# One block for the first four heads' scores, and the last maxima but one moved up to the last scores, in a fused adapter and transformer kernel

## The chip, the cores and the metric

The kernel runs on one core of a Trainium2 chip. What is measured is the device time of one execution in microseconds (us). Before the change it is 332.83 us, the median of 3 runs (332.78 to 332.97). For such a kernel the engines matter in this way: TensorE (PE in the profile, its weight loads PEld) multiplies matrices and writes to PSUM, which has eight banks; ScalarE (ACT) does exponentials, GELU and copies; VectorE (DVE) does maxima, subtractions and statistics; GpSimd (POOL) does some elementwise work; SyncE (SP) issues the transfers. The engines run side by side and wait for one another by semaphores.

## The reference, cut to what matters

Eight sequences (B = 8) of 256 tokens with 256 features pass an adapter whose weights are generated per sequence, and then one transformer block with 16 heads of width 16:

```python
down = relu(einsum('bld,bnd->bln', x, Wd_b) + bd)
x = x + einsum('bln,bdn->bld', down, Wu_b) + bu
h = layernorm(x) * g1 + b1
q, k, v = split(h @ W_qkv.T + b_qkv, 3)           # 16 heads of 16
attn = softmax(einsum('bhqd,bhkd->bhqk', q, k) / sqrt(16))
x = x + (einsum('bhqk,bhkd->bhqd', attn, v) @ W_o.T + b_o) * a1
h = layernorm(x) * g2 + b2
x = x + (gelu_tanh(h @ W_f1.T + b_f1) @ W_f2.T + b_f2) * a2
```

The result is float32. The large products are made of three products each, with a high and a low part of either factor (`three`, line 967).

## The kernel before, in words

**Stages.** The first third of the time goes to stages that generate the adapter weights and compute the adapter, the first normalisation and q, k and v for six of the sequences. After that comes the main loop, `for i in range(B)`, with one pass for each sequence i. The change touches the passes with i from 2 to 7. One such pass holds four kinds of work for three sequences at once: the attention of sequence i, the row maxima of sequence i + 1, the first half of the MLP of sequence a = i - 1, and the rest of the second half of the MLP of sequence c = i - 2.

**Order.** Nothing is scheduled by a program: each engine's instructions stand in the order in which the code is written, and TensorE's are in the loop at the end of the file. Every wait is written out (`wait_ge`). An engine that waits does nothing that stands behind the wait.

**Heads and pairs.** Heads are handled in pairs. For a pair, `score_pair(i, n)` (line 1146, its matmuls on L1155) computes the transposed scores of heads n and n + 1, each into a bank of its own. The two heads use the two row halves of the array; the profile writes this tiling as 64\*128. ScalarE then takes the exponential of each head (L655) from its bank into `probs`. `max_pair(b, n)` (L1131) computes untransposed scores of the next sequence with the same tiling, and VectorE reduces each head to its row maximum (L792), 128x512 elements at once. `values(i, s, t)` (L1173) multiplies the probabilities of group s, four heads, by v; this uses four column strips of the array, 128\*32. All other matmuls here have the full array, 128\*128: `mlp_in`, `mlp_out` and `project_o` (all through L972) and the transposes (L1005, L1012, L1183, L1140).

**A pass on TensorE, before.** Scores 0, `mlp_out` tile 4 of c (6 matmuls), scores 2, `mlp_out` tile 5, the transposes of h2 of sequence a (L1012), scores 4 with maxima 0, `mlp_out` tile 6, scores 6 with maxima 2, values group 0, and so on with maxima always four heads behind the scores, to scores 14 with maxima 10, values group 2, maxima 12, values group 3, maxima 14. Then come tiles of `mlp_in` of a with the transposes of the attention output (`o_transpose`, L1183), of the maxima (`negmax_transpose`, L1140) and of the divided output (`o_back`, L1005) between them, then `project_o` and `mlp_out` tiles 0 to 3 of a.

**Banks.** Scores use banks 0, 1, 2 (`S_BANKS`) in turn, maxima use 3, 4, 5 (`M_BANKS`) in turn. The first MLP product uses bank 7 for its first two tiles and then `M_BANKS[m % 3]` (`f1_bank`). A semaphore says when a bank may be written again: `exp_done` counts exponentials, `sm_read` row maxima, `gelu_done` GELUs.

**ScalarE in a pass.** 16 exponentials, with the high part of h2T (`h2T_high`, L498) after the fourth and a copy of the attention output (`copy_o`, L554) after the twelfth and after the last. Then the table for GELU is loaded (L566), and GELUs (L571), high parts (L580), the copy of the transposed maxima (`copy_negmax`, L550) and the high part of oT (L506) follow. `o_back` on TensorE waits for that copy of the maxima (`negmaxT_ready`) and for VectorE's division (`o_ready`).

Of the kernel before, what the change touches and what calls it, by code (L numbers as in the profile page):

```python
# [7 lines left out]
ACT = mybir.ActivationFunctionType  # L8
AX = mybir.AxisListType

B = 8
P = 256
# [3 lines left out]
NH, DH = 16, 16  # L16
# [11 lines left out]
G, NE, RT, ROWS, PP, SET = 2, 4, 2, 64, 4, 4  # L28
# [4 lines left out]
LAG = 4  # L33
# [28 lines left out]
S_BANKS = (0, 1, 2)  # L62
M_BANKS = (3, 4, 5)
VAL, ACC = 6, 7
# [4 lines left out]
def build(nc, x_tok, x_feat, cols_in, hbd_in, ident_in, base_in, small_w, wc_in, wqkv_in, wf1_in, wdelta_in,  # L69
          wf2_in, wo_in, rows_in, bcrow_in, out):  # L70
    ctx = ExitStack()
    with ctx:
        def sb(name, shape, dt=FP32):
            return ctx.enter_context(nc.sbuf_tensor(name, shape, dt))

        def at(name, shape, offset, dt=FP32):
            return nc.alloc_sbuf_tensor_at(name, shape, dt, offset=offset)
# [11 lines left out]
        def slot_at(i):  # L89
            return ring_at + i * CHUNK * 4  # L90
        q_stack = [at(f"q_stack{i}", [128, NE, G, P], slot_at(i), F32R) for i in range(2)]
        k_stack = [at(f"k_stack{i}", [128, NE, G, P], slot_at(2 + i), F32R) for i in range(2)]
        probs = [at(f"probs{i}", [128, PP, TT, P], slot_at(4 + i)) for i in range(2)]
# [58 lines left out]
        negmax = sb("negmax", [128, TT, NH])  # L152
# [13 lines left out]
        PS = ctx.enter_context(nc.psum_tensor("PS", [128, 8, 512], FP32))  # L166

        def bank(n):
            return PS[:, n, :]

        def bank2(n):
            return PS[:, n, :].rearrange("p (t n) -> p t n", t=TT)
# [55 lines left out]
        def down_bank(b):  # L228

            return B_Q if b == 1 else B_DN  # L230

        def f1_bank(c, m):

            return (S_BANKS[1] if c == B - 1 else ACC) if m == 0 else M_BANKS[m % 3]

        def out_bank(c, t):

# [242 lines left out]
        def _(act):  # L480
# [84 lines left out]
            def table(func):  # L565
                act.activation(scrap[:, 1:2], scrap[:, 0:1], func)  # L566
# [78 lines left out]
            for i in range(B):  # L645
                for n in range(NH):
                    s, j = n // PP, n % PP
                    act.wait_ge(st_done, 8 * i + n // 2 + 1)
                    if i == 0 and n == 0:
                        act.wait_ge(down_done, B)  # L650
                    if i == 0 and n == PP:
                        act.wait_ge(qk_saved[0], 16 * (FRONTS // 2))
                    if s >= 2 and j == 0:
                        act.wait_ge(pv_done, SET * i + s - 1)
                    act.activation(probs[s % 2][:, j].rearrange("p t q -> p (t q)"), bank(S_BANKS[n % 3]), ACT.Exp,  # L655
                                   scale=DH ** -0.5).then_inc(exp_done, 1)
                    if i >= 1 and n == (5 if i == 1 else 3):
                        h2T_high(i - 1)
                    if n == 11:
                        copy_o(i, 0)  # L660
                    if i == 0 and n == 3:
                        act.wait_ge(h1tr_done, B)
                        act.wait_ge(v_done, B - 2)
                        high_of(h1T[1][0], (B_H1, B_DN), B - 1, M_G1, M_B1, 2).then_inc(h1T_hi, 1)
                    if i == 0 and n == 5:
                        k_high(B - 2, ACC)
                    if i == 0 and n >= 9 and n % 2 == 1:
                        weights_high(wf2, wf2_f, ld_wf2, (n - 9) // 2, 4)
                    if i == 0 and n == 13:
                        copy_v(B - 2, ACC)  # L670
                    if i == 1 and n == 3:
                        copy_v(B - 1, ACC)
                copy_o(i, 1)
                c = i - 1
                if i == 0:
                    copy_negmax(1)
                    oT_high(0)
                    q_high(B - 1, ACC)
                    k_high(B - 1, M_BANKS[1])
                else:  # L680
# [12 lines left out]
                    if i + 1 < B:  # L693
                        oT_high(i)
                    gelu_high(c, 1)
                    for m in (2, 3):
                        gelu(c, m)
                        gelu_high(c, m)
                    if i + 1 < B:
                        table(ACT.Exp)  # L700
# [6 lines left out]
        def _(dve):  # L707
# [78 lines left out]
                    dve.wait_ge(h2T_lo, a)  # L786
                whole_of(h2T_f, banks, a, M_G2, M_B2, a + 3).then_inc(h2T_f_ready, 1)

            def row_max(b, n, banks=M_BANKS):
                g, e, r = place(n)  # L790
                dve.wait_ge(sm_done, 8 * b + n // 2 + 1)
                dve.tensor_reduce(negmax[:, :, r * NE * G + e * G + g], bank2(banks[n % len(banks)]),  # L792
                                  AX.X, ALU.max, negate=True).then_inc(sm_read, 1)

            def o_divided(i):
# [121 lines left out]
            for i in range(B):  # L917
                c = i - 1
# [47 lines left out]
        def _(pe):  # L966
# [137 lines left out]
                if t == TT - 1:  # L1104
                    m.then_inc(v_done, 1)

            def max_pair(b, n, banks=M_BANKS):
                if n == 0:
                    pe.wait_ge(stacked[b % 2], 16 * 6 * (b // 2 + 1))
                    if b >= 3:  # L1110
                        pe.wait_ge(gelu_done, 4 * (b - 2))
                if b == 0 and n == 0:
                    pe.wait_ge(dve_cond, 4)
                if b == 0 and n >= 4 and banks[0] == M_BANKS[0]:

                    pe.wait_ge(sm_read, n if n - 2 not in (2, 8) else n - 2)
                if b >= 1 and n >= 2:
                    pe.wait_ge(sm_read, NH * b + n - 1)
                if n == 2 and b == 1:
                    pe.wait_ge(h1T_hi, B)  # L1120
                    pe.wait_ge(h1T_f_ready, B)
                if n == 0 and b == 2:
                    pe.wait_ge(k_lo, B)
                if n == 2 and b >= 2:
                    pe.wait_ge(h2T_hi, b - 1)
                    pe.wait_ge(h2T_f_ready, b - 1)
                for t in range(TT):
                    for r in range(RT):
                        g, e, _ = place(n + r)
                        row = r * ROWS  # L1130
                        m = pe.matmul(PS[:, banks[(n + r) % len(banks)], t * P:(t + 1) * P],  # L1131
                                      q_stack[b % 2][row:row + MROW, e, g, t * 128:(t + 1) * 128],
                                      k_stack[b % 2][row:row + MROW, e, g, :], start=True, stop=True)
                m.then_inc(sm_done, 1)
# [11 lines left out]
                    pe.matmul(PS[:, at_, 0:P], wqkv[0][:, 0, 0:128], wqkv[0][:, 0, 0:P], start=True, stop=True)  # L1146

            def score_pair(i, n):
                if n >= 2:
                    pe.wait_ge(exp_done, NH * i + n - 1)  # L1150
                for t in range(TT):
                    for r in range(RT):
                        g, e, _ = place(n + r)
                        row = r * ROWS
                        m = pe.matmul(PS[:, S_BANKS[(n + r) % 3], t * P:(t + 1) * P],  # L1155
                                      k_stack[i % 2][row:row + MROW + 1, e, g, t * 128:(t + 1) * 128],
                                      q_stack[i % 2][row:row + MROW + 1, e, g, :], start=True, stop=True)
                m.then_inc(st_done, 1)
# [19 lines left out]

            def o_transpose(i):
                pe.wait_ge(o_copied, 2 * i + 2)  # L1180
                for t in range(TT):
                    for s in range(SET):
                        m = pe.transpose(PS[:, S_BANKS[t], s * 128:(s + 1) * 128], o_aug[:, s, t * 128:(t + 1) * 128],  # L1183
                                         ident[:, :])
                m.then_inc(otr_done, 1)
# [130 lines left out]
            for n in range(NCHUNK // 2):  # L1316
# [4 lines left out]
                if n == 0:  # L1321
                    pe.wait_ge(ld_small, 16)
                    for f in range(KT):
                        m = pe.matmul(PS[:, 4, f * B:(f + 1) * B], wt1[:, f * 128:(f + 1) * 128], cond_t,
                                      start=True, stop=True)
# [55 lines left out]
            for i in range(B):  # L1381
                a, c = i - 1, i - 2
                more = i + 1 < B
# [1 line left out]
                if i >= 1:  # L1385
                    pe.wait_ge(a1o_ready, i)
                for n in range(0, NH, RT):
                    score_pair(i, n)
                    if i == 1 and n in (2, 4):
                        keep_busy(M_BANKS[2], 6)  # L1390
                    if i == 1 and n == 4:
# [3 lines left out]
                        keep_busy(ACC, 8)  # L1395
                    if n >= LAG and more:
                        max_pair(i + 1, n - LAG)
                    if n in (6, 10, 14):
                        values(i, (n - 6) // 4, 0)
                        values(i, (n - 6) // 4, 1)  # L1400
# [20 lines left out]
                    if c >= 0 and n == 12:  # L1421
                        pe.wait_ge(a2y_ready, c + 1)
                        mlp_in(a, 0, 0)
                        mlp_in(a, 0, 1)
                if more:
                    max_pair(i + 1, NH - LAG)
                values(i, SET - 1, 0)
                values(i, SET - 1, 1)
# [113 lines left out]
```

## Time and profile before

| | |
|---|---|
| median of 3 runs | 332.83 us (332.78 to 332.97) |
| profiled execution | 334.56 us |
| its span, first to last instruction | 332.8 us |
| granted TensorE clock | full speed in all 40 slices |
| TensorE busy (PE) | 305.2 us, 92% of the span |
| weight loads (PEld) | 237.1 us, 71% |
| VectorE (DVE) busy | 207.7 us, 62% |
| ScalarE (ACT) busy | 207.2 us, 62% |
| GpSimd (POOL) busy | 109.5 us, 33% |

The engine rows of a trace give the start of a group of like instructions, its busy time, the engine, the line, output and inputs, and the count. Matmuls overlap: a full matmul is shown with 0.28 us or so, but the next one starts before it has ended. What a matmul costs is therefore read from start to start. Since the profiled execution has its own time, sums are made against it and then set beside the median.

### The profile page before, as it was taken

How to read it: one execution, taken by the hardware profiler on the slowest of the kernel's cores; microseconds unless marked ns; L12 is line 12 of the kernel's file. 1: busy time of each engine (PE TensorE's matmuls, PEld its weight loads, DVE VectorE, ACT ScalarE, POOL GpSimd, SP SyncE). 2: the span in 40 equal slices, each digit the busy share in tenths (PEclk: the TensorE clock that was granted, in tenths of full speed). 3: DMA queues.
4: the chain of work that ended last, by engine and by line, in shares of the span. 5: the costliest groups of instructions: out<-in, count | busy, mean ns of one | idle time of the engine just before them, and what ended most of it. 6: DMA issues, size and time to landing. Idle time of an engine off the chain costs nothing.

```text
span 332.8 us, 6669 instructions
## 1 busy us (share of the span) xinstructions
PE 305.2 (92%) x2644; PEld 237.1 (71%) x2644; DVE 207.7 (62%) x420; ACT 207.2 (62%) x416; POOL 109.5 (33%) x100
## 2 busy tenths in 40 slices
PE   0589879979999899999999999999999999999996
PEld 0133228968889668779769769868877977967995
DVE  0022216856998876787686686787777697721852
ACT  0132104557675964778769759768777786886560
POOL 5000625565352540750440440431233233143220
PEclk9999999999999999999999999999999999999999
DMA  7999999949856236333053044024123211001000
GB/s 268 426 425 422 420 390 406 390 184 301 310 215 207 112 96 210 145 98 97 2 151 105 2 114 138 7 69 140 49 65 101 92 26 41 2 19 49 1 33 32
DMA packets 17743, 52.89 MB, mean 159 GB/s; under 512 B 2080, under 2 KB 4768, under 8 KB 14256
## 3 DMA queue, kind: packets, MB, share of 16 engines
q1 hardware_dynamic: 17712, 52.46, 43.5%
q8 instruction: 21, 0.34, 0.4%
q14 instruction: 10, 0.08, 0.1%
HBM read 41.82 MB, written 10.50 MB: 157 GB/s over the span
## 4 chain that ended last, share of the span: by engine, by line
PE 75%; DMA 11%; ACT 6%; DVE 3%; issue 2%; SPq 1%; POOL 1%; DVEq 0%; ACTq 0%; POOLq 0%
PE PS L972 38%; PE PS L1173 9%; PE PS L1155 7%; DMA ring<-wdelta_in 6%; PE PS L1131 5%; PE PS L1275 3%; DMA wqkv_f<-wqkv_in 3%; DMA base<-base_in 2%; PE PS L1005 2%; ACT h2T_hi L498 2%; PE PS L1183 2%; PE PS L998 2%; PE PS L987 1%; ACT probs L655 1%; PE PS L1012 1%
## 5 line engine op out<-in xcount | busy, mean ns | idle before, releaser
L792 DVE TENSOR_REDUCE negmax<-PS 128x2 f32<-128x512 f32 x128 | 82.3, 685 | 15.2 <-PE PS L1131 12.6
L655 ACT ACTIVATE probs<-PS 128x512 f32<-128x512 f32 x128 | 69.5, 598 | 29.4 <-PE PS L1155 28.6
L373 POOL TENSOR_TENSOR rs<-ve,neghalf 128x2 f32<-128x2 f32 x16 | 13.8, 864 | 90.4 <-DVE ve L723 90.0
L972 PE MATMUL PS<-wf_hi,g_hi 128*128 128x256 f32 x128 | 38.8, 303 | 0.0
L972 PE MATMUL PS<-h2T_hi,wf_hi 128*128 128x256 f32 x124 | 38.1, 308 | 0.0
L1275 PE MATMUL PS<-ring,hbd 128*32 128x512 f32 x128 | 26.0, 690 | 12.7 <-DMA base<-base_in 11.3
L972 PE MATMUL PS<-wf_lo,g_hi 128*128 128x256 f32 x128 | 36.2, 283 | 0.0
L972 PE MATMUL PS<-wf_hi,g_lo 128*128 128x256 f32 x128 | 36.1, 282 | 0.0
L972 PE MATMUL PS<-h2T_lo,wf_hi 128*128 128x256 f32 x124 | 34.9, 282 | 0.0
L972 PE MATMUL PS<-h2T_hi,wf_lo 128*128 128x256 f32 x124 | 34.9, 281 | 0.0
L1173 PE MATMUL PS<-probs,v_all 128*32 128x256 f32 x512 | 34.3, 385 | 0.2 <-ACT probs L655 0.2
L1155 PE MATMUL PS<-q_stack,k_stack 64*128 64x256 f32 x256 | 32.1, 329 | 1.8 <-ACT probs L655 0.8
L1155 PEld LDWEIGHTS PS<-q_stack,k_stack 64*128 64x128 f32 x256 | 19.1, 184 | 15.3 <-ACT probs L655 10.1
L571 ACT ACTIVATE gelu_f<-PS,cols 128x256 f32<-128x256 f32 x64 | 26.4, 464 | 2.6 <-PE PS L1229 2.4
L1131 PE MATMUL PS<-k_stack,q_stack 63*128 63x256 f32 x256 | 27.6, 296 | 0.2
L709 DVE TENSOR_TENSOR g_lo<-gelu_f,g_hi 128x512 fp32r<-128x512 f32 x32 | 22.0, 687 | 8.7 <-ACT g_hi L580 8.7
L832 DVE SCALAR_TENSOR_TENSOR w_ad<-PS,base 128x512 f32<-128x512 f32 (+2 forms) x11 | 8.6, 815 | 29.5 <-PE PS L1284 26.3
L972 PEld LDWEIGHTS PS<-wf_hi,g_hi 128*128 128x128 f32 x128 | 24.3, 190 | 3.2
L1131 PEld LDWEIGHTS PS<-k_stack,q_stack 63*128 63x128 f32 x256 | 19.4, 186 | 8.5 <-DVE negmax L792 6.7
L972 PEld LDWEIGHTS PS<-h2T_hi,wf_hi 128*128 128x128 f32 x124 | 23.5, 190 | 2.6 <-DVE negmax L792 1.0
L972 PEld LDWEIGHTS PS<-wf_lo,g_hi 128*128 128x128 f32 x128 | 24.5, 191 | 0.0
L972 PEld LDWEIGHTS PS<-wf_hi,g_lo 128*128 128x128 f32 x128 | 24.5, 191 | 0.0
(140 smaller groups left out, 669.1 us busy)
## 6 DMA issues: line engine op xcount, KB each, us to landing
ring<-wdelta_in SPq DMA_DIRECT2D x15, 1024.0 KB, 17.1
qk_scr<-qk_parts SPq DMA_DIRECT2D x7, 1024.0 KB, 6.1
q_stack<-qk_scr SPq DMA_DIRECT2D x24, 256.0 KB, 3.3
k_stack<-qk_scr SPq DMA_DIRECT2D x24, 256.0 KB, 3.5
wf_f<-wf_in SPq DMA_DIRECT2D x2, 1024.0 KB, 13.1
a<-a_scr SPq DMA_DIRECT2D x8, 256.0 KB, 3.3
out<-X SPq DMA_DIRECT2D x7, 256.0 KB, 2.6
ring<-wdelta_in SPq DMA_DIRECT2D x2, 512.0 KB, 20.1
```

The costliest lines, as they stand in the source:

```text
L373: pool.tensor_tensor(rs[:, :], ve[:, :], neghalf[:, :], ALU.pow).then_inc(rs_ready, 1)
L498: last = act.activation(out_[:, f, :], PS[:, banks[f], 0:P], ACT.Identity, scale=mod[:, g + f, b:b + 1], bias=mod[:, beta + f, b:b + 1])
L571: last = act.activation(gelu_f[:, f, :], PS[:, f1_bank(c, m), f % 2 * P:(f % 2 + 1) * P], ACT.Gelu_apprx_tanh, bias=column(C_BF1 + f))
L655: act.activation(probs[s % 2][:, j].rearrange("p t q -> p (t q)"), bank(S_BANKS[n % 3]), ACT.Exp, scale=DH ** -0.5).then_inc(exp_done, 1)
L709: return dve.tensor_tensor(lo, x, hi.bitcast(FP32), ALU.subtract)
L792: dve.tensor_reduce(negmax[:, :, r * NE * G + e * G + g], bank2(banks[n % len(banks)]), AX.X, ALU.max, negate=True).then_inc(sm_read, 1)
L832: dve.scalar_tensor_tensor(w_ad[:, b0:b1, c0:c0 + nc_].rearrange("p b c -> p c b"), at_.rearrange("p (c b) -> p c b", b=B)[:, :, b0:b1], D ...
L972: m = pe.matmul(out_, lhs[a], rhs[c], start=first and i == 0 and a == c == 0, stop=last and i == n - 1 and a == 1, **kw)
L1131: m = pe.matmul(PS[:, banks[(n + r) % len(banks)], t * P:(t + 1) * P], q_stack[b % 2][row:row + MROW, e, g, t * 128:(t + 1) * 128], k_stac ...
L1155: m = pe.matmul(PS[:, S_BANKS[(n + r) % 3], t * P:(t + 1) * P], k_stack[i % 2][row:row + MROW + 1, e, g, t * 128:(t + 1) * 128], q_stack[i ...
L1173: m = pe.matmul(PS[32 * j:32 * j + 32, VAL, s % 2 * P:(s % 2 + 1) * P], v_all[:, i, t, c:c + 32], probs[s % 2][:, j, t, :], start=t == 0, ...
L1275: m = pe.matmul(PS[to:to + 32, b2 % 2, :], hbd[:, k, :], data[:, k, j, :], start=k == 0, stop=k == KH - 1)
```

## The change

Three things change, all in passes with i of 2 or more.

- Scores 2 are issued right behind scores 0. Heads 0 to 3 are then in banks 0, 1, 2 and 4 (`s_bank`), and head n from 4 on is in bank (n - 1) % 3. Scores 2 wait for the GELUs of the pass before in place of an exponential, and scores 4 wait for two exponentials in place of three. Maxima 0 (for sequences 3 and up) also wait for the fourth exponential, since one of their banks is bank 4.
- While there is a next sequence, maxima 12 are issued right behind maxima 10, and values groups 2 and 3 then follow each other. Head 13 of these maxima goes to a score bank, bank 0, and heads 14 and 15 to banks 4 and 5 (`max_bank`). Maxima 12 wait for ten reduced heads in place of eleven and for exponential 14. The first `o_transpose` matmul, which overwrites bank 0, also waits for 14 reduced heads.
- The second, third and fourth bank of the first MLP product are now banks 3, 4, 5 (`f1_bank`) for sequences c of 1 and up.

Pass 7 has no next sequence, so only the first of these moves anything there. Passes 0 and 1 stay as they were.

```diff
@@ -229,9 +229,24 @@
+        def s_bank(i, n):
+
+            if i < 2 or n < 3:
+                return S_BANKS[n % 3]
+            return M_BANKS[1] if n == 3 else S_BANKS[(n - 1) % 3]
+
         def f1_bank(c, m):
 
-            return (S_BANKS[1] if c == B - 1 else ACC) if m == 0 else M_BANKS[m % 3]
+            if m == 0:
+                return S_BANKS[1] if c == B - 1 else ACC
+            return M_BANKS[m % 3 if c == 0 else m - 1]
+
+        def max_bank(b, n):
+
+
+            if b < 3 or n < 13:
+                return M_BANKS[n % 3]
+            return s_bank(b - 1, 13) if n == 13 else M_BANKS[n - 13]
...
@@ -1104,18 +1119,24 @@
-            def max_pair(b, n, banks=M_BANKS):
+            def max_pair(b, n, banks=None):
                 if n == 0:
                     pe.wait_ge(stacked[b % 2], 16 * 6 * (b // 2 + 1))
                     if b >= 3:
                         pe.wait_ge(gelu_done, 4 * (b - 2))
+
+                        pe.wait_ge(exp_done, NH * (b - 1) + 4)
...
-                if b >= 1 and n >= 2:
+                if b >= 3 and n >= 12:
+                    pe.wait_ge(sm_read, NH * b + n - 2)
+                elif b >= 1 and n >= 2:
                     pe.wait_ge(sm_read, NH * b + n - 1)
+                if b >= 3 and n == 12:
+                    pe.wait_ge(exp_done, NH * (b - 1) + 14)
...
             def score_pair(i, n):
-                if n >= 2:
+                if i >= 2 and n == 2:
+                    pe.wait_ge(gelu_done, 4 * (i - 1))
+                elif i >= 2 and n == 4:
+                    pe.wait_ge(exp_done, NH * i + 2)
+                elif n >= 2:
                     pe.wait_ge(exp_done, NH * i + n - 1)
...
@@ -1178,6 +1203,9 @@
             def o_transpose(i):
                 pe.wait_ge(o_copied, 2 * i + 2)
+                if 2 <= i < B - 1:
+
+                    pe.wait_ge(sm_read, NH * (i + 1) + 14)
...
@@ -1385,7 +1413,10 @@
                 for n in range(0, NH, RT):
-                    score_pair(i, n)
+                    if i < 2 or n != 2:
+                        score_pair(i, n)
+                    if i >= 2 and n == 0:
+                        score_pair(i, 2)
...
                     if n >= LAG and more:
                         max_pair(i + 1, n - LAG)
+                    if n == NH - 2 and i >= 2 and more:
+                        max_pair(i + 1, NH - LAG)
...
-                if more:
+                if more and i < 2:
                     max_pair(i + 1, NH - LAG)
                 values(i, SET - 1, 0)
                 values(i, SET - 1, 1)
```

The start of pass 3 on TensorE, before. The rows on L1155 are scores (four matmuls a pair), those with wf are `mlp_out`:

```order
L1155 MATMUL PS<-q_stack_51,k_stack_53 128x256 [waits a1o_ready,m_stacked]
L1155 MATMUL PS<-q_stack_51,k_stack_53 128x256 x3
L972 MATMUL PS<-wf_hi,g_hi 128x256 [waits g_lo_done]
L972 MATMUL PS<-wf_lo,g_hi 128x256
L972 MATMUL PS<-wf_hi,g_lo 128x256
L972 MATMUL PS<-wf_hi,g_hi 128x256
L972 MATMUL PS<-wf_lo,g_hi 128x256
L972 MATMUL PS<-wf_hi,g_lo 128x256
L1155 MATMUL PS<-q_stack_51,k_stack_53 128x256 [waits exp_done]
L1155 MATMUL PS<-q_stack_51,k_stack_53 128x256 x3
```

The same place after the change, where L1180 is the score line and L987 the line of the three products:

```order
L1180 MATMUL PS<-q_stack_51,k_stack_53 128x256 [waits a1o_ready,m_stacked]
L1180 MATMUL PS<-q_stack_51,k_stack_53 128x256 x3
L1180 MATMUL PS<-q_stack_51,k_stack_53 128x256 [waits gelu_done]
L1180 MATMUL PS<-q_stack_51,k_stack_53 128x256 x3
L987 MATMUL PS<-wf_hi,g_hi 128x256 [waits g_lo_done]
```

The second score pair has moved ahead of six matmuls of the full array; all twelve now stand in one piece ahead of the transposes of h2.

The end of the attention in pass 3 on TensorE, before. L1155 is scores 14, L1131 are maxima 10, 12 and 14, L1173 are values groups 2 and 3:

```order
L1155 MATMUL PS<-q_stack_51,k_stack_53 128x256 [waits exp_done]
L1155 MATMUL PS<-q_stack_51,k_stack_53 128x256 x3
L1131 MATMUL PS<-k_stack_52,q_stack_50 128x256 [waits sm_read]
L1131 MATMUL PS<-k_stack_52,q_stack_50 128x256 x3
L1173 MATMUL PS<-probs_54,v_all 32x256 [waits o_copied,exp_done]
L1173 MATMUL PS<-probs_54,v_all 32x256 x7
L1131 MATMUL PS<-k_stack_52,q_stack_50 128x256 [waits sm_read]
L1131 MATMUL PS<-k_stack_52,q_stack_50 128x256 x3
L1173 MATMUL PS<-probs_55,v_all 32x256 [waits exp_done]
L1173 MATMUL PS<-probs_55,v_all 32x256 x7
L1131 MATMUL PS<-k_stack_52,q_stack_50 128x256 [waits sm_read]
L1131 MATMUL PS<-k_stack_52,q_stack_50 128x256 x3
```

The same place after the change, where L1152 are the maxima and L1198 the values:

```order
L1180 MATMUL PS<-q_stack_51,k_stack_53 128x256 [waits exp_done]
L1180 MATMUL PS<-q_stack_51,k_stack_53 128x256 x3
L1152 MATMUL PS<-k_stack_52,q_stack_50 128x256 [waits sm_read]
L1152 MATMUL PS<-k_stack_52,q_stack_50 128x256 x3
L1152 MATMUL PS<-k_stack_52,q_stack_50 128x256 [waits exp_done,sm_read]
L1152 MATMUL PS<-k_stack_52,q_stack_50 128x256 x3
L1198 MATMUL PS<-probs_54,v_all 32x256 [waits o_copied,exp_done]
L1198 MATMUL PS<-probs_54,v_all 32x256 x7
L1198 MATMUL PS<-probs_55,v_all 32x256 [waits exp_done]
L1198 MATMUL PS<-probs_55,v_all 32x256 x7
L1152 MATMUL PS<-k_stack_52,q_stack_50 128x256 [waits sm_read]
L1152 MATMUL PS<-k_stack_52,q_stack_50 128x256 x3
```

Maxima 12 have moved ahead of values group 2, so the two values groups follow each other. On the other engines no instruction moves; only banks change there.

## Rows read from the trace of the kernel before

**Rows 1.** Windows: sum; PE, PEld, DVE, ACT, POOL busy (count); clock, DMA, GB/s

```profile
210.38:236.68 26.30, 26.04 (x257) 21.24 (x256) 19.67 (x38) 20.18 (x39) 7.62 (x8) 1.00 0.26 82
```

**Rows 2.** Chain of waits, 209 to 237 us: start, duration, what

```profile
214.75 0.49 ACT probs L655
...
215.29 0.51 PE PS L1155 x4
...
229.54 0.11 issue
...
230.28 6.47 PE PS L972 x54
```

**Rows 3.** TensorE in order of time, start of pass 4: start, busy

```profile
210.38 0.50 PE L1155 MATMUL PS<-q_stack,k_stack 64*128 64x256 f32 x4
210.81 0.39 PE L972 MATMUL PS<-wf_hi,g_hi 128*128 128x256 f32 x1
...
211.72 0.50 PE L1155 MATMUL PS<-q_stack,k_stack 64*128 64x256 f32 x4
...
212.97 0.60 PE L1012 MATMUL PS<-ident,h 128*128 128x128 f32 x4
...
213.84 0.40 PE L1131 MATMUL PS<-k_stack,q_stack 63*128 63x256 f32 x4
```

**Rows 4.** ScalarE there; in brackets its idle time before, and the releaser

```profile
210.92 1.09 ACT L655 ACTIVATE probs<-PS 128x512 f32<-128x512 f32 x2 [1.25 <-PE PS L1155]
212.26 1.09 ACT L655 ACTIVATE probs<-PS 128x512 f32<-128x512 f32 x2 [0.25 <-PE PS L1155]
213.61 1.15 ACT L498 ACTIVATE h2T_hi<-PS,mod 128x256 fp32r<-128x256 f32 x2 [0.26 <-PE PS L1012]
```

**Rows 5.** VectorE there, the last step to h2

```profile
211.49 0.74 DVE L732 TENSOR_SCALAR h<-X,mv,rs 128x256 f32<-128x256 f32 x2 [0.59 <-POOL rs L373]
```

**Rows 6.** TensorE in order of time, end of the attention of pass 4

```profile
222.50 0.50 PE L1155 MATMUL PS<-q_stack,k_stack 64*128 64x256 f32 x4
222.84 0.40 PE L1131 MATMUL PS<-k_stack,q_stack 63*128 63x256 f32 x4
223.17 1.07 PE L1173 MATMUL PS<-probs,v_all 128*32 128x256 f32 x16
224.17 0.50 PE L1131 MATMUL PS<-k_stack,q_stack 63*128 63x256 f32 x4
224.60 1.07 PE L1173 MATMUL PS<-probs,v_all 128*32 128x256 f32 x16
225.60 0.50 PE L1131 MATMUL PS<-k_stack,q_stack 63*128 63x256 f32 x4
226.06 0.38 PE L972 MATMUL PS<-h2T_hi,wf_hi 128*128 128x256 f32 x1
...
229.65 0.63 PE L1005 MATMUL PS<-ident,o_tok 128*128 128x128 f32 x4
```

**Rows 7.** ScalarE from there to the copy of the maxima

```profile
223.05 1.09 ACT L655 ACTIVATE probs<-PS 128x512 f32<-128x512 f32 x2 [1.12 <-PE PS L1155]
225.74 0.60 ACT L554 ACTIVATE o_aug<-PS 128x512 f32<-128x512 f32 x1 [1.60 <-PE PS L1173]
...
229.15 0.36 ACT L550 ACTIVATE negmaxT<-PS 16x256 fp32r<-16x256 f32 x1
```

**Rows 8.** VectorE's reductions of heads 10 to 15, in narrow stretches of pass 4

```profile
223.28 1.29 DVE L792 TENSOR_REDUCE negmax<-PS 128x2 f32<-128x512 f32 x2 [0.99 <-PE PS L1131]
...
224.71 1.29 DVE L792 TENSOR_REDUCE negmax<-PS 128x2 f32<-128x512 f32 x2
...
226.15 1.29 DVE L792 TENSOR_REDUCE negmax<-PS 128x2 f32<-128x512 f32 x2
```

**Rows 9.** TensorE in pass 7, where values groups 2 and 3 are already neighbours

```profile
300.45 0.50 PE L1155 MATMUL PS<-q_stack,k_stack 64*128 64x256 f32 x4
...
302.13 1.07 PE L1173 MATMUL PS<-probs,v_all 128*32 128x256 f32 x16 [0.18 <-ACT probs L655]
```

More of the change, by code:

```diff
@@ L654, in _ @@
                         act.wait_ge(pv_done, SET * i + s - 1)
-                    act.activation(probs[s % 2][:, j].rearrange("p t q -> p (t q)"), bank(S_BANKS[n % 3]), ACT.Exp,
+                    act.activation(probs[s % 2][:, j].rearrange("p t q -> p (t q)"), bank(s_bank(i, n)), ACT.Exp,
                                    scale=DH ** -0.5).then_inc(exp_done, 1)
@@ L787, in h2T_whole, with row_max @@
                 whole_of(h2T_f, banks, a, M_G2, M_B2, a + 3).then_inc(h2T_f_ready, 1)
-            def row_max(b, n, banks=M_BANKS):
+            def row_max(b, n, banks=None):
                 g, e, r = place(n)
                 dve.wait_ge(sm_done, 8 * b + n // 2 + 1)
-                dve.tensor_reduce(negmax[:, :, r * NE * G + e * G + g], bank2(banks[n % len(banks)]),
+                dve.tensor_reduce(negmax[:, :, r * NE * G + e * G + g], bank2(banks[n % len(banks)] if banks else max_bank(b, n)),
                                   AX.X, ALU.max, negate=True).then_inc(sm_read, 1)
@@ L1111, in max_pair @@
                         pe.wait_ge(gelu_done, 4 * (b - 2))
+                        pe.wait_ge(exp_done, NH * (b - 1) + 4)
                 if b == 0 and n == 0:
                     pe.wait_ge(dve_cond, 4)
-                if b == 0 and n >= 4 and banks[0] == M_BANKS[0]:
+                if b == 0 and n >= 4 and banks == M_BANKS[:2]:
                     pe.wait_ge(sm_read, n if n - 2 not in (2, 8) else n - 2)
-                if b >= 1 and n >= 2:
+                if b >= 3 and n >= 12:
+                    pe.wait_ge(sm_read, NH * b + n - 2)
+                elif b >= 1 and n >= 2:
                     pe.wait_ge(sm_read, NH * b + n - 1)
+                if b >= 3 and n == 12:
+                    pe.wait_ge(exp_done, NH * (b - 1) + 14)
                 if n == 2 and b == 1:
@@ L1130, in max_pair @@
                         row = r * ROWS
-                        m = pe.matmul(PS[:, banks[(n + r) % len(banks)], t * P:(t + 1) * P],
+                        m = pe.matmul(PS[:, banks[(n + r) % len(banks)] if banks else max_bank(b, n + r), t * P:(t + 1) * P],
                                       q_stack[b % 2][row:row + MROW, e, g, t * 128:(t + 1) * 128],
@@ L1154, in score_pair @@
                         row = r * ROWS
-                        m = pe.matmul(PS[:, S_BANKS[(n + r) % 3], t * P:(t + 1) * P],
+                        m = pe.matmul(PS[:, s_bank(i, n + r), t * P:(t + 1) * P],
                                       k_stack[i % 2][row:row + MROW + 1, e, g, t * 128:(t + 1) * 128],
```

## The prediction

> **What bounds the kernel now.** I read the windows of one pass first: from score to score a pass takes 26.30 us, and TensorE is busy for 26.04 of them at a granted clock of 1.00, against 19.67 for VectorE and 20.18 for ScalarE [rows 1]. So TensorE sets the pass, either by its own work or by short waits. Then the chain of waits: it stays on TensorE except in two places. Behind the transposes of h2 it goes through ScalarE's high part of h2T and one exponential to scores 6 [rows 2], and ahead of `o_back` 0.11 us stand as issue, with the row after it at 230.28 [rows 2]. Last the order of time, from start to start, since it is there that the cost of a change of tiling is seen.
>
> A full matmul costs 6.47 / 54 = 0.12 us in a run of its kind [rows 2]. A pair of scores followed by maxima of the same tiling costs 222.84 - 222.50 = 0.34; maxima behind them, ahead of values, 223.17 - 222.84 = 0.33 [rows 6]. A pair that stands alone costs more: scores 210.81 - 210.38 = 0.43 [rows 3], maxima 224.60 - 224.17 = 0.43 [rows 6]. And six full matmuls with scores ahead and the transposes behind take 212.97 - 211.72 - 0.43 = 0.82, which is 6 x 0.12 + 0.10; with scores behind too, 211.72 - 210.81 = 0.91 [rows 3]. So a lone pair between full matmuls pays 0.09 on its way in, 0.09 on itself and 0.10 on the way out.
>
> **Part 1, scores 2 behind scores 0** (passes 2 to 7, six times). From scores 0 to the transposes of h2 it now takes 212.97 - 210.38 = 2.59 us [rows 3]. Afterwards: 0.34 (scores 0, same tiling next) + 0.43 (scores 2) + 12 x 0.12 + 0.10 (twelve full matmuls) = 2.31. The transposes start 0.28 us earlier, at 212.69 in pass 4's times. Is anything else late then?
> - Scores 2 wait for the GELUs. ScalarE did them before the table load and has been idle for 1.25 us at 210.92 [rows 4]: no wait at 210.72.
> - The transposes need h2. VectorE ends it at 211.49 + 0.74 = 212.23 [rows 5], 0.46 before 212.69.
> - ScalarE's four exponentials now come without the gap of 0.25: 210.92 + 2 x 1.09 = 213.10 or less [rows 4]. The transposes' results come at 213.61 - 0.28 = 213.33, so h2T still waits for TensorE, not for ScalarE.
> - The new wait of maxima 0 for exponential 3: maxima 0 stand at 213.84 - 0.28 = 213.56 [rows 3], and the exponential has ended at 213.10. Behind that wait stand `mlp_out` tile 6 and scores 6, which the whole chain goes through; the margin is 0.4 us.
>
> Since h2T and exponential 4, which release scores 6, start from the transposes, that stretch moves by 0.28 as well, and so does all that TensorE paces. I take 0.28 in each pass: 6 x 0.28 = 1.68 us.
>
> **Part 2, maxima 12 behind maxima 10** (passes 2 to 6, five times). From 222.50 on, the present order is scores 0.34, maxima 0.33, values 1.00, maxima 0.43, values 1.00 (224.60 to 225.60), maxima 0.46 (225.60 to 226.06) [rows 6]. Afterwards: scores 0.34, maxima 0.34, maxima 0.33, values X, values 1.00, maxima. What values cost with values behind them (X) no row shows: in pass 7, where they are neighbours, the second group waits for its exponential (0.18 idle) [rows 9]. Bounds: it costs no more than now, 1.00. From below, one group's matmul starts span about 0.69 us (1.07 busy less 0.38 for the last one), and one more step of 0.69 / 15 gives 0.74. I take 0.91, less by the 0.09 that scores save when their neighbour has the same tiling, which is the nearest row. Values 3 then start at 222.50 + 0.34 + 0.34 + 0.33 + 0.91 = 224.42, in place of 224.60: about 0.19 earlier, with 0.10 and 0.36 as ends. The exponentials of heads 14 and 15 end at 223.05 + 1.09 = 224.14 [rows 7], so they don't hold it.
>
> Two things follow from values 3, and both have to move for TensorE to gain.
> - The first `mlp_in` behind maxima 14 waits for 14 reductions. VectorE does heads 10 and 11 from 223.28 to 224.57, then stands still until 224.71, because maxima 12 have only just been made [rows 8]. Made 0.6 us earlier, they let it go on: two starts are 0.61 apart (1.29 - 0.68), so heads 12 and 13 start at 224.50 and 225.11 and end at 225.79, in place of 224.71 + 1.29 = 226.00. TensorE is ready at 224.42 + 1.00 + 0.43 = 225.85. Either way `mlp_in` starts near 225.86, 0.20 before 226.06.
> - ScalarE copies the output when values 3 end; it had been idle for 1.60 us [rows 7]. From there its work is without a gap to the copy of the maxima, 229.15 + 0.36 = 229.51, and `o_back` starts behind it at 229.65 [rows 6, 7]. As values 3 end 0.19 earlier, the copy does too, and TensorE also arrives earlier by 0.20. `o_back` moves by 0.19.
>
> The extra wait of `o_transpose` for 14 reductions is already met: the `mlp_in` ahead of it waits for the same 14. Maxima 12 wait for ten reductions, met since VectorE had idled 0.99 us before 223.28 [rows 8]. Part 2 gives 5 x 0.19 = 0.95 us, with 5 x 0.10 = 0.50 and 5 x 0.36 = 1.80 as ends.
>
> **Sum.** 1.68 + 0.95 = 2.63 us. The profiled execution took 334.56 us with a span of 332.8, so 331.93 for it; it is 1.73 above the median, which then goes from 332.83 to 330.20. The likeliest case's own range is 329.35 (1.68 + 1.80) to 330.65 (1.68 + 0.50).
>
> **A rule weighed.** The rows show that a lone pair costs 0.09 + 0.09 + 0.10 us beside full matmuls [rows 3]. The Trainium skill's page TensorEngine Tiling (Array Packing), Key Properties, says that a change of tiling mode drains TensorE, while tiles of one mode work independently. By that rule two values groups next to each other would have no drain between them at all, which is the first rival below; that the changes of tiling cost something here, 0.28 us a block, the trace agrees.
>
> **Rivals.**
> - *Values behind values cost only the next step, X = 0.74.* For it: the sixteen matmuls of a group start 0.046 us apart on the mean, and the rest of the 1.00 may all be the way out. Against: nothing in the trace shows values at 0.74. Values 3 would be ready at 224.25 and exponential 15 is there by about 224.20. ScalarE's chain then moves by 0.36; `mlp_in` still waits for VectorE's 225.79, but TensorE has slack ahead of `o_back`, so it moves by 0.36. Time: 332.83 - 1.68 - 1.80 = 329.35. Chance 0.2.
> - *Part 1 is swallowed on the way to h2T.* If h2 itself or ScalarE holds the transposes or h2T where they are now, the 0.28 is spent in a longer wait at scores 6, and only part 2 is left: 332.83 - 0.95 = 331.88. Against: margins of 0.46 and 0.23 us [rows 4, 5]. Chance 0.11.
> - *The change saves no change of tiling worth having.* Scores behind scores, or values behind values, may cost what a lone block costs: the saving of 0.09 is seen only between scores and maxima. Then both parts give nothing, 332.8. Chance 0.10.
> - *Slower: maxima 0 wait for exponential 3.* Heads 0 to 3 are now released by one run of ScalarE. If exponentials 2 and 3 are held up, TensorE stands at maxima 0 with tile 6 and scores 6 behind. It begins to cost at a delay of 0.4 us and makes the kernel slower from 0.4 + 0.28 + 0.19 = 0.87 us on. For a delay as long as the longest idle time there, 1.25 us [rows 4], it is 1.25 - 0.87 = 0.38 us in each of five passes, 332.83 + 1.9 = 334.7. Against: these exponentials follow each other at 0.55 us in every row. With other mishaps of this sign, chance 0.05.
>
> **How the numbers follow.** Forecast 0.54, the rivals 0.20, 0.11, 0.10, 0.05. What a measurement of this kernel can tell from no change is 0.2%, 0.67 us. The forecast, the first and the second rival are faster by more than that: 0.85. No change 0.10, slower 0.05. The range from 329.0 to 332.0 holds the first three and leaves out the last two; its ends are the first rival's time and the second's with a little for what lies between runs.
>
> **What would show it.** In the profile after: scores 0 to the transposes of h2 2.31 us; scores 6 still released by an exponential that follows h2T; maxima 0 without an idle time ahead of them; values 3 about 1.92 us behind scores 14 (2.10 now); heads 10 to 13 reduced without a gap; the `mlp_in` behind maxima 14 3.36 us behind scores 14 (3.56 now); `o_back` 6.96 us behind scores 14 (7.15 now); passes 2 to 6 of 25.83 us in place of 26.30. The prediction is wrong if scores 2 cost more than 0.43 next to scores 0, if `o_back` waits for something that does not move, or if a pass shortens in one place and the chain crosses to VectorE or ScalarE in another.

## The result and the profile after

The changed kernel takes 328.94 us, the median of 4 runs (328.73 to 329.71), against 332.87 us for the kernel before (4 runs). The ratio is 0.9884 with a 95% interval of 0.9868 to 0.9900. That is 3.9 us less where 2.6 were forecast; 328.94 is 0.06 us under the lower end of the stated range.

The profiled execution took 328.73 us with a span of 326.9, 5.9 us less than the span before. Not all of that is the change: pass 2 begins at 155.87 us in this trace and at 157.78 in the one before, and nothing ahead of it was changed. From pass 2 on the two traces are alike apart from the change, and the passes are what should be compared. Pass 4 by windows:

```profile
207.04:232.63 25.59, 25.38 (x255) 21.15 (x255) 19.58 (x38) 20.07 (x39) 7.61 (x7) 1.00 0.27 85
```

It is 25.59 us, against 26.30 [rows 1]. TensorE's busy time falls by 0.66 us although the change removes no matmul, and TensorE still sets the pass. Over the whole loop, scores 0 of passes 2 and 7 and the transposes of h2 of pass 7, before:

```profile
157.78 0.50 PE L1155 MATMUL PS<-q_stack,k_stack 64*128 64x256 f32 x4
...
289.27 0.50 PE L1155 MATMUL PS<-q_stack,k_stack 64*128 64x256 f32 x4
...
291.87 0.60 PE L1012 MATMUL PS<-ident,h 128*128 128x128 f32 x4
```

The same after:

```profile
155.87 0.74 PE L1180 MATMUL PS<-q_stack,k_stack 64*128 64x256 f32 x8
...
283.79 0.74 PE L1180 MATMUL PS<-q_stack,k_stack 64*128 64x256 f32 x8
...
286.00 0.60 PE L1027 MATMUL PS<-ident,h 128*128 128x128 f32 x4
```

Passes 2 to 6 go from 289.27 - 157.78 = 131.49 us to 283.79 - 155.87 = 127.92 us: 3.57 us. Pass 7 gives 0.39 more, since its transposes of h2 come 286.00 - 283.79 = 2.21 us behind its scores 0 in place of 291.87 - 289.27 = 2.60. Together that is 3.96 us, near the measured 3.93.

TensorE in order of time, the start of pass 4, which answers to [rows 3], and the end of its attention, which answers to [rows 6]; start, busy, line, count. L1180 are scores, L1152 maxima, L1198 values, L1027 the transposes of h2, L1020 those of the divided output:

```profile
207.04 0.74 PE L1180 MATMUL PS<-q_stack,k_stack 64*128 64x256 f32 x8
207.71 0.39 PE L987 MATMUL PS<-wf_hi,g_hi 128*128 128x256 f32 x1
...
209.25 0.60 PE L1027 MATMUL PS<-ident,h 128*128 128x128 f32 x4
209.78 0.50 PE L1180 MATMUL PS<-q_stack,k_stack 64*128 64x256 f32 x4
210.12 0.40 PE L1152 MATMUL PS<-k_stack,q_stack 63*128 63x256 f32 x4
...
211.57 0.51 PE L1180 MATMUL PS<-q_stack,k_stack 64*128 64x256 f32 x4
...
218.78 0.50 PE L1180 MATMUL PS<-q_stack,k_stack 64*128 64x256 f32 x4
219.13 0.64 PE L1152 MATMUL PS<-k_stack,q_stack 63*128 63x256 f32 x8
219.69 1.93 PE L1198 MATMUL PS<-probs,v_all 128*32 128x256 f32 x32
221.56 0.51 PE L1152 MATMUL PS<-k_stack,q_stack 63*128 63x256 f32 x4
222.11 0.39 PE L987 MATMUL PS<-h2T_hi,wf_hi 128*128 128x256 f32 x1
...
225.60 0.63 PE L1020 MATMUL PS<-ident,o_tok 128*128 128x128 f32 x4
```

Both score pairs together take 207.71 - 207.04 = 0.67 us. The step to the transposes of h2 is 209.25 - 207.04 = 2.21 us, where it was 2.59. From scores 14 to the matmuls of the MLP it is 222.11 - 218.78 = 3.33 (3.56 before), and to the transposes of the divided output 225.60 - 218.78 = 6.82 (7.15 before). So a pass saves 0.38 at its start and 0.33 at its end. Between the two parts nothing moved: 211.57 - 209.25 = 2.32 and 218.78 - 211.57 = 7.21, as before.

ScalarE at the same two places, which answers to [rows 4, 7]:

```profile
207.59 2.07 ACT L670 ACTIVATE probs<-PS 128x512 f32<-128x512 f32 x4 [1.24 <-PE PS L1180]
209.89 1.15 ACT L513 ACTIVATE h2T_hi<-PS,mod 128x256 fp32r<-128x256 f32 x2 [0.23 <-PE PS L1027]
...
219.33 1.09 ACT L670 ACTIVATE probs<-PS 128x512 f32<-128x512 f32 x2 [1.12 <-PE PS L1180]
...
221.69 0.60 ACT L569 ACTIVATE o_aug<-PS 128x512 f32<-128x512 f32 x1 [1.28 <-PE PS L1198]
...
225.10 0.36 ACT L565 ACTIVATE negmaxT<-PS 16x256 fp32r<-16x256 f32 x1
```

The four exponentials are one run and end at 209.66; maxima 0, which now wait for the fourth, start at 210.12, without an idle time in front of them. h2T still waits for TensorE (0.23 idle). The output's copy starts 221.69 - 218.78 = 2.91 us behind scores 14, against 3.24, and the copy of the maxima ends at 225.46.

VectorE's maxima 10 to 15, which answer to [rows 8]:

```profile
219.57 3.83 DVE L807 TENSOR_REDUCE negmax<-PS 128x2 f32<-128x512 f32 x6 [1.00 <-PE PS L1152]
```

The chain of waits at the end of the attention has a new member. Start, duration, what:

```profile
219.29 0.26 PE PS L1152 x4
219.54 0.02 issue
219.57 2.50 DVE negmax L807 x4
222.06 0.04 issue
222.11 0.97 PE PS L987 x6
```

The six reductions take 3.83 us without a gap, where they had 4.16 with two. Four of them now stand on the chain itself: TensorE is done with maxima 14 before the fourteenth head is reduced and waits for it.

### The profile page after: what moved, and what is told of

It is laid out like the page before. It is cut to its first block, busy times and chain, and to the rows that moved or that the text cites. A ratio compares the mean times of both kernels' runs of the same rounds, so it can differ in the third digit from the quotient of the medians.

```text
span 326.9 us, 6679 instructions
## 1 busy us (share of the span) xinstructions
PE 301.2 (92%) x2644; PEld 235.9 (72%) x2644; DVE 207.2 (63%) x420; ACT 206.3 (63%) x416; POOL 109.4 (33%) x100
## 4 chain that ended last, share of the span: by engine, by line
PE 71%; DMA 11%; DVE 7%; ACT 6%; issue 2%; SPq 1%; POOL 1%; DVEq 0%; ACTq 0%; POOLq 0%
PE PS L987 39%; PE PS L1180 7%; PE PS L1198 6%; DMA ring<-wdelta_in 6%; DVE negmax L807 4%; PE PS L1152 4%; PE PS L1303 3%; DMA wqkv_f<-wqkv_in 3%; PE PS L1020 2%; DMA base<-base_in 2%; ACT h2T_hi L513 2%; PE PS L1211 2%; PE PS L1013 2%; PE PS L1002 1%; ACT probs L670 1%
## 5 line engine op out<-in xcount | busy, mean ns | idle before, releaser
L987 PE MATMUL PS<-h2T_hi,wf_hi 128*128 128x256 f32 x124 | 38.1, 308 | 0.2
L987 PE MATMUL PS<-wf_hi,g_hi 128*128 128x256 f32 x128 | 38.2, 298 | 0.0
L987 PE MATMUL PS<-wf_lo,g_hi 128*128 128x256 f32 x128 | 36.2, 283 | 0.0
L987 PE MATMUL PS<-wf_hi,g_lo 128*128 128x256 f32 x128 | 36.1, 282 | 0.0
L987 PE MATMUL PS<-h2T_lo,wf_hi 128*128 128x256 f32 x124 | 34.9, 282 | 0.0
L987 PE MATMUL PS<-h2T_hi,wf_lo 128*128 128x256 f32 x124 | 34.9, 281 | 0.0
L1198 PE MATMUL PS<-probs,v_all 128*32 128x256 f32 x512 | 33.2, 384 | 0.2 <-ACT probs L670 0.2
L1180 PE MATMUL PS<-q_stack,k_stack 64*128 64x256 f32 x256 | 30.5, 324 | 1.9 <-ACT probs L670 1.1
L1180 PEld LDWEIGHTS PS<-q_stack,k_stack 64*128 64x128 f32 x256 | 18.7, 184 | 14.5 <-ACT probs L670 10.1
L1152 PE MATMUL PS<-k_stack,q_stack 63*128 63x256 f32 x256 | 26.3, 292 | 0.2
L987 PEld LDWEIGHTS PS<-wf_hi,g_hi 128*128 128x128 f32 x128 | 24.4, 191 | 2.4
L987 PEld LDWEIGHTS PS<-h2T_hi,wf_hi 128*128 128x128 f32 x124 | 23.5, 190 | 3.0 <-DVE negmax L807 1.4
L987 PEld LDWEIGHTS PS<-wf_lo,g_hi 128*128 128x128 f32 x128 | 24.5, 191 | 0.0
L987 PEld LDWEIGHTS PS<-wf_hi,g_lo 128*128 128x128 f32 x128 | 24.5, 191 | 0.0
L1152 PEld LDWEIGHTS PS<-k_stack,q_stack 63*128 63x128 f32 x256 | 19.1, 186 | 6.4 <-DVE negmax L807 4.6
```

Source lines behind the costliest of these rows:

```text
L987: m = pe.matmul(out_, lhs[a], rhs[c], start=first and i == 0 and a == c == 0, stop=last and i == n - 1 and a == 1, **kw)
L1152: m = pe.matmul(PS[:, banks[(n + r) % len(banks)] if banks else max_bank(b, n + r), t * P:(t + 1) * P], q_stack[b % 2][row:row + MROW, e, ...
L1180: m = pe.matmul(PS[:, s_bank(i, n + r), t * P:(t + 1) * P], k_stack[i % 2][row:row + MROW + 1, e, g, t * 128:(t + 1) * 128], q_stack[i % 2 ...
L1198: m = pe.matmul(PS[32 * j:32 * j + 32, VAL, s % 2 * P:(s % 2 + 1) * P], v_all[:, i, t, c:c + 32], probs[s % 2][:, j, t, :], start=t == 0, ...
```

## The experiments

The kernels were timed in two groups of four, each group on one chip. In the first group, the two parts alone, the maxima on 64 rows and the relaxed wait, the kernel before took 333.01 us; in the second, the other four, 333.00 us.

**Each part alone.** The first kernel has the block of scores at the start of the pass and nothing else of the change; the second has the move of maxima 12 with its banks and nothing else. The waits and banks that belong to the other part are put back as well; the cuts below show the main lines.

```diff
 e1, against the changed kernel
...
-            return s_bank(b - 1, 13) if n == 13 else M_BANKS[n - 13]
+            return M_BANKS[n % 3]
...
-                    if n == NH - 2 and i >= 2 and more:
-                        max_pair(i + 1, NH - LAG)
...
-                if more and i < 2:
+                if more:
                     max_pair(i + 1, NH - LAG)
```

> Part 1 alone: scores 2 behind scores 0 with heads 0 to 3 in banks 0, 1, 2, 4; maxima 12 stay behind values group 2 and all banks of maxima and of the MLP stay as before. Theory A (each part gives what its own stretch shows in the changed kernel): the stretch from scores 0 to the transposes of h2 is 2.21 us instead of 2.59, which is 0.38 us in each of six passes, 2.3 us, so about 330.6 us. Rival B (the gain of the change comes mainly from the end of the attention, the start is swallowed by the wait of scores 6 for its exponential): no more than 0.6 us, 332.2 us or above.

```diff
 e2, against the changed kernel
...
-            return M_BANKS[1] if n == 3 else S_BANKS[(n - 1) % 3]
+            return S_BANKS[n % 3]
...
-                    if i < 2 or n != 2:
-                        score_pair(i, n)
-                    if i >= 2 and n == 0:
-                        score_pair(i, 2)
+                    score_pair(i, n)
```

> Part 2 alone: maxima 12 behind maxima 10, head 13 in the bank of score head 13 (bank 1), values groups 2 and 3 neighbours; the scores keep their order and banks. Theory A: from scores 14 to the transposes of the divided output 6.82 us instead of 7.15, 0.33 us in each of five passes, 1.65 us, so about 331.2 us. Rival B: more than 2.5 us, 330.3 or below. If the two parts help each other beyond their sum, e1 and e2 together fall short of 3.9 us.

Measured: 330.71 us for the first (ratio 0.9928, interval 0.9911 to 0.9944) and 331.21 us for the second (0.9949, 0.9934 to 0.9964). Against 333.01 these are 2.30 and 1.80 us, near the 2.28 and 1.65 expected from six times 0.38 and five times 0.33; together 4.1, against 3.9 to 4.0 for the whole. The traces say it pass by pass. With part 1 alone, scores 0, the transposes of h2 and the next scores 0:

```profile
208.31 0.74 PE L1174 MATMUL PS<-q_stack,k_stack 64*128 64x256 f32 x8
...
210.52 0.60 PE L1025 MATMUL PS<-ident,h 128*128 128x128 f32 x4
...
234.23 0.74 PE L1174 MATMUL PS<-q_stack,k_stack 64*128 64x256 f32 x8
```

With part 2 alone, scores 14, the transposes of the divided output and the next scores 0:

```profile
220.09 0.50 PE L1172 MATMUL PS<-q_stack,k_stack 64*128 64x256 f32 x4
...
226.91 0.63 PE L1018 MATMUL PS<-ident,o_tok 128*128 128x128 f32 x4
...
233.94 0.50 PE L1172 MATMUL PS<-q_stack,k_stack 64*128 64x256 f32 x4
```

With part 1 the stretch takes 210.52 - 208.31 = 2.21 us and the pass 234.23 - 208.31 = 25.92, which is 0.38 less than 26.30. With part 2 the stretch takes 226.91 - 220.09 = 6.82 us and the pass, from scores 0 at 207.98, 25.96: 0.34 less. Theory A holds for both: the parts add up, and each gives what its own stretch shows. Both rivals B fall.

**Are 64 rows and 63 rows different tilings?** After the result I knew that scores with scores cost less than I had taken, and the profile writes scores as 64\*128 and maxima as 63\*128. So the 0.34 us from scores to maxima might hold a change of tiling. The cut leaves out the transfer that clears the 64th row.

```diff
...
-                                      q_stack[b % 2][row:row + MROW, e, g, t * 128:(t + 1) * 128],
-                                      k_stack[b % 2][row:row + MROW, e, g, :], start=True, stop=True)
+                                      q_stack[b % 2][row:row + MROW + 1, e, g, t * 128:(t + 1) * 128],
+                                      k_stack[b % 2][row:row + MROW + 1, e, g, :], start=True, stop=True)
```

> The changed kernel with the maxima's matmuls on 64 rows of the stacks in place of 63, as the scores have; the 64th row, which holds the maxima of an earlier sequence, is cleared by one small transfer for each sequence. Theory C (scores followed by maxima cost 0.34 us and like followed by like 0.24 because 64 and 63 rows are different tilings to TensorE): each step from scores to maxima falls to about 0.24; some 0.1 us at five places of each of the passes 2 to 6 shows in the time (the one in front of scores 6 is covered by the wait for the exponential), so 2.5 us or a little more with passes 0 and 1: about 326 us. Rival D (the 0.10 us are the price of another stack, of swapped operands or of the wait for VectorE, not of the row count): step stays at 0.34, time within 0.3 us of the changed kernel, 328.9 us.

Measured: 328.98 us (ratio 0.9876), the changed kernel's time. TensorE in order of time:

```profile
209.97 0.50 PE L1190 MATMUL PS<-q_stack,k_stack 64*128 64x256 f32 x4
210.31 0.40 PE L1162 MATMUL PS<-k_stack,q_stack 64*128 64x256 f32 x4
210.64 0.39 PE L997 MATMUL PS<-wf_hi,g_hi 128*128 128x256 f32 x1
```

The maxima (L1162) now have 64\*128, and the step from scores to them is still 210.31 - 209.97 = 0.34. Theory C falls. Rival D had the step and the time right, but not its reason, as the next experiment shows: there is no price on that step to explain. From scores to the full matmul behind the maxima these rows give 0.67 us, the same as for two score pairs in the changed kernel. Kind, operands, waits and row count make no difference; a block of two pairs costs 0.67.

**What does one more pair in a block cost?** In the kernel before, the four matmuls of scores 0 are issued twice.

```diff
-                for t in range(TT):
...
+                for _ in range(2 if i >= 2 and n == 0 else 1):
+                    for t in range(TT):
...
```

> The kernel before with the four matmuls of scores 0 issued twice in passes 2 to 7, into the same banks with the same values. Theory G (a block of n pairs of this tiling costs 0.19 + 0.24 n us, way in and way out being paid once): the block of scores 0 goes from 0.43 to 0.67 us, 6 x 0.24 = 1.4 us slower than before, about 334.3 us. Rival H (my sum: 0.34 for a pair with a neighbour behind it and then 0.43 for the last): the block takes 0.77 us, 6 x 0.34 = 2.0 us slower, about 334.9 us.

Measured: 334.30 us, 1.30 us slower than before (ratio 1.0041, interval 1.0026 to 1.0056). Theory G's 1.4 us are inside the interval (0.9 to 1.9 us), rival H's 2.0 outside. The trace says the same more sharply. Scores 0 of pass 2 are at 156.15 and those of pass 7 at 288.83:

```profile
156.15 0.74 PE L1156 MATMUL PS<-q_stack,k_stack 64*128 64x256 f32 x8
...
288.83 0.74 PE L1156 MATMUL PS<-q_stack,k_stack 64*128 64x256 f32 x8
```

Five passes take 132.68 us in place of 131.49: 0.24 us each, not 0.34.

Single matmuls of the changed kernel, read in narrow windows of pass 4, show where the rest of a block's time lies. A pair is two steps, each with one matmul in either row half. In the block of scores 14 and maxima 10 and 12 they start at 218.78, 219.01, 219.13, 219.25, 219.36 and 219.48, and values follow at 219.69. A step is 0.12 us, but the first is 0.23 and the last 0.21: 0.10 on the way in and 0.09 on the way out, once for a block.

**What holds the end of the attention after the change?** In the changed kernel two engines are close to each other there: VectorE with the fourteenth reduction, and ScalarE with the copy of the maxima. The first experiment takes some of VectorE's hold away, the second ScalarE's, the third both. Bank 3, into which the first of these matmuls write, held head 12, so 13 reductions are enough. Bank 6 is free once the output has been copied.

```diff
 e5 and e7
-                    pe.wait_ge(sm_read, NH * (c + 2) + 13 + m4)
+                    pe.wait_ge(sm_read, NH * (c + 2) + (13 if c >= 1 and m4 == 1 else 13 + m4))
 e8 and e7, in negmax_transpose, copy_negmax and o_back
-                n = M_BANKS[0] if b == 0 else S_BANKS[2]
+                n = (M_BANKS[0], S_BANKS[2])[b] if b < 2 else VAL
...
-                if i + 1 < B:
+                if i == 0:
                     pe.wait_ge(negmaxT_ready, i + 2)
```

> The changed kernel with the first matmuls of the MLP behind maxima 14 waiting for 13 reduced heads in place of 14 (their bank held head 12). Theory E (behind that place the pass is held by ScalarE's copy of the transposed maxima, which goes back to the end of values 3): those matmuls start 0.1 us earlier, the transposes of the divided output stay 6.8 us behind scores 14, time unchanged at 328.9 us within 0.2. Rival F (VectorE's 14 reductions hold the pass): 0.12 us in each of five passes, 0.6 us, about 328.3 us.

> The changed kernel with the maxima transposed into bank 6 alone; the wait stays at 14. Theory E: the transposes of the divided output are then released by TensorE's own order, 0.17 us earlier, five passes, 0.8 us, about 328.1 us. Rival F: unchanged, 328.9 us.

> The changed kernel with both: the matmuls behind maxima 14 wait for 13 reduced heads, and the maxima are transposed into bank 6 (free once the attention output is copied) instead of bank 2, so that the transposes of the divided output no longer wait for ScalarE's copy of the maxima. Theory E (after the change that copy holds the pass, with VectorE's reductions 0.12 us behind it): the transposes of the divided output go from 6.82 us behind scores 14 to 6.53 or so, 0.26 to 0.29 us in each of five passes, about 1.3 us, 327.6 us. Rival F (the copy does not hold the pass): 328.9 us.

> The changed kernel unaltered, on the same chip as the three others, as the yardstick for them: 328.9 us within 0.3; a pass of 25.58 us between scores 0 and scores 0.

Measured: the relaxed wait alone 329.44 us (328.92 to 330.51, a wide spread), the bank alone 327.93, both 327.73, the changed kernel again 329.05 (329.00 to 329.12), with a pass of 25.59 us. The relaxed wait alone misses theory E's 328.9 within 0.2, though two of its four runs (328.92 and 328.98) are there and its pass in the trace, 25.58 us, is that of the changed kernel; its time was not taken beside the changed kernel. TensorE with the relaxed wait alone; scores 14, the MLP's matmuls, the transposes of the divided output:

```profile
219.97 0.50 PE L1180 MATMUL PS<-q_stack,k_stack 64*128 64x256 f32 x4
...
223.18 0.39 PE L987 MATMUL PS<-h2T_hi,wf_hi 128*128 128x256 f32 x1
...
226.79 0.63 PE L1020 MATMUL PS<-ident,o_tok 128*128 128x128 f32 x4
```

The matmuls come 3.21 us behind scores 14 in place of 3.33, and the transposes still 6.82: what TensorE gained it lost again in front of them, where the chain of waits has 0.12 us of issue. Rival F for this kernel falls. With the bank alone:

```profile
218.71 0.50 PE L1180 MATMUL PS<-q_stack,k_stack 64*128 64x256 f32 x4
...
222.03 0.39 PE L987 MATMUL PS<-h2T_hi,wf_hi 128*128 128x256 f32 x1
...
225.37 0.60 PE L1020 MATMUL PS<-ident,o_tok 128*128 128x128 f32 x4
...
232.38 0.74 PE L1180 MATMUL PS<-q_stack,k_stack 64*128 64x256 f32 x8
```

The MLP's matmuls stay 3.32 us behind scores 14, where VectorE holds them, but the transposes come 6.66 us behind scores 14, 0.16 earlier, as theory E had it (0.17). The pass takes 25.40 us (from 206.98), 0.19 less. The 1.1 us are more than the 0.8 expected, because pass 1 gains too: its `o_back` is also released from that wait, and from its transposes of h2 to scores 0 of pass 2 it takes 156.17 - 133.47 = 22.70 us, against 156.25 - 133.31 = 22.94. With both edits:

```profile
218.43 0.50 PE L1180 MATMUL PS<-q_stack,k_stack 64*128 64x256 f32 x4
...
221.63 0.39 PE L987 MATMUL PS<-h2T_hi,wf_hi 128*128 128x256 f32 x1
...
224.97 0.60 PE L1020 MATMUL PS<-ident,o_tok 128*128 128x128 f32 x4
...
227.59 0.36 PE L987 MATMUL PS<-wo_hi,oT_hi 128*128 128x256 f32 x1
...
232.07 0.74 PE L1180 MATMUL PS<-q_stack,k_stack 64*128 64x256 f32 x8
```

The transposes are 6.54 us behind scores 14, 0.28 earlier, as theory E had it (6.53). From there to the next scores 0 it is 7.10 us where it was 7.03 (232.63 - 225.60 in the changed kernel), so 0.21 arrives in a pass. The 0.07 lie at the first matmuls of `project_o`, which needs oT from ScalarE and VectorE: the first of them starts 0.14 us behind the end of VectorE's low part of oT (227.45), where it was 0.20 in the changed kernel, and the second product of three matmuls follows 228.03 - 227.59 = 0.44 us behind it, where it was 228.59 - 228.22 = 0.37. That the wait moved on to there is likely; it was not tested. This kernel takes 327.73 us, ratio 0.9841 to the kernel before (0.9826 to 0.9855), 1.3 us under the changed kernel of its group. Most of that is the bank's: with it alone the pass is 25.40 us, with both edits 25.38.

## Why the prediction was right, and where its sum was not

The direction and the places were as predicted. The forecast of 2.63 us was too small by 1.3 us, a third of the measured 3.9. The sum has 11 times the same term too large by 0.10, 1.1 us, and the cost of values with values behind them too large by 0.04 in five passes, 0.2 us.

- **What bounds the kernel: right.** TensorE sets the pass, before and after.
- **The cost of a pair in a block: wrong, and the term that was mis-sized.** I read 0.34 us from scores to maxima as the cost of a pair with a neighbour, and then charged the last pair of a block the full 0.43 of a lone one: 0.77 for two. But the rows before held a block of two, and it is 223.17 - 222.50 = 0.67 [rows 6]; likewise its second pair leaves after 0.33, not 0.43. A lone pair costs 0.43, two cost 0.67, and three cost 219.69 - 218.78 = 0.91: 0.19 for going in and out and 0.24 for each pair. The way in was inside the 0.34 already, and I paid it twice. One more pair measured 0.24 when scores 0 were issued twice.
- **Part 1: right in place, 0.28 should have been 0.38.** Scores 0 to the transposes of h2 took 2.21, not 2.31. With 0.67 in the sum it gives 0.67 + 12 x 0.12 + 0.10 = 2.21. Over six passes 0.6 us of the miss. Scores 2 did not wait for the GELUs, h2 and ScalarE were not late, scores 6 are still released by exponential 4, and the stretch behind kept its length.
- **Part 2: right in mechanism, 0.19 should have been 0.33.** Of the 0.14 us missing, 0.10 are again the block, now three pairs (0.91, not 1.01). The rest is values behind values: 221.56 - 219.69 = 1.87 for both groups, less 1.00 for the last one, so X = 0.87 where I took 0.91 from the saving of scores; that my guess came so near is luck, as the first rival below shows. Over five passes 0.7 us. Together with part 1 that is 1.3 us, the whole miss.
- **VectorE and ScalarE: right.** The gap between the reductions closed as predicted; the MLP's matmuls came 3.33 us behind scores 14 (3.36 predicted), now held by the fourteenth reduction. `o_back` followed the end of values 3 at the same distance as before: 229.65 - 225.60 = 4.05 then [rows 6], 225.60 - 221.56 = 4.04 now. The kernels with the relaxed wait and the other bank show that this copy of the maxima is what holds it: freeing VectorE's hold alone gained nothing, freeing ScalarE's alone gained 1.1 us. I had said that both engines had to move for TensorE to gain. In the changed kernel that is only half so: ScalarE's copy comes last, and VectorE's hold, 3.33 - 3.21 = 0.12 us, is covered by it. One of my signs of being wrong did appear, the chain crosses to VectorE for 2.50 us of a pass; it costs nothing there for the same reason.
- **The rivals.** Values behind values did cost only the next step, as the first rival had it, but the step was mis-sized. I had spread the sixteen starts of a group evenly, 0.69 / 15 = 0.046 us. In narrow windows of the changed kernel they stand in four waves of four: group 2 at 219.69, 219.93, 220.15 and 220.36, group 3 at 220.58, 220.79, 221.01 and 221.23, and maxima 14 at 221.56. The trace before has the same waves, at 223.17, 223.41, 223.62 and 223.84. The step from group to group, 0.22 us, is that between waves, so nothing is left there for a change of tiling or for exponential 15, which had ended at 220.42. Group 2 so takes 220.58 - 219.69 = 0.89 us in place of the rival's 0.74, and group 3 takes 0.98. What the Trainium skill's page TensorEngine Tiling (Array Packing), Key Properties, says of a drain at a change of mode agrees with the trace: 0.19 us inside each block of pairs, 0.13 for values, and nothing between like groups. The time came near this rival's 329.35 only because the blocks of pairs cost less than in the sum; that the range reached almost as far as the measured time is luck. Part 1 swallowed: refuted by the first part alone, 2.3 us. No saving from neighbours: refuted by both. Maxima 0 waiting for exponential 3: it ended at 209.66, 0.46 us ahead of them.

Where the 0.38 us of part 1 come from can now be stated whole: a lone pair among full matmuls costs 0.43, plus 0.19 that the full matmuls around it pay (0.09 ahead of it and 0.10 behind), 0.62 in all, and in a block only 0.24. Each change between pairs and full matmuls costs 0.19: 0.09 on the last step before it and 0.10 on the first step behind it, and part 1 removes two of them.

## What to carry to other kernels

Read the cost of a block of like matmuls from the first start in it to the first start behind it, for blocks of one and of two, and take the difference; the first step inside a block holds the way in, and adding a lone block's cost to it counts that twice. Where matmuls of different tilings alternate, moving one next to a like one saved about 0.35 us a time here, if the waits on both sides of it allow. After such a move look at each engine that was just behind TensorE: here another bank, and with it one wait less, gave another 1.1 us, and a second relaxed wait on top of it 0.2.

## What the runs showed of the hardware that was not expected

The row count made no difference: matmuls on 63 and on 64 rows of each half of the array follow each other as if they were of one kind (0.34 us to the second, 0.67 for the block, with either count). And the sixteen matmuls of a values group, on four strips, start in four waves of four, 0.22 us from wave to wave and 0.01 within one. Two groups in a row take 1.87 us where two lone ones take 2.00: the 0.13 saved are the way out and the way in between them, less than the 0.19 of a paired block.
